# Feed-forward weights prepared during the last round of cross attention, and index rows in quarters, in a decoder layer

## The edit

The feed-forward weights are loaded into buffers that cross attention no longer needs in its last batch: `q[0]`, `off`, the pieces of batch 2. VectorE scales and rounds the three matrices between the four gathers of the last round, into the memory of the one-hot rows. TensorE transposes them ahead of the last transposes and of the output projection, and ScalarE copies them out. The largest magnitude of the first three batches is reduced after the last gather, that of the fourth batch at the start of feed forward. Apart from this, the index rows take 32 partitions for two heads where they took 64 for four, in four quarters of the partitions, and each of the two matmuls of a broadcast takes the 32 rows of its own quarter. `near` holds 10 blocks of 128 columns where it held 40, and the index rows take 32 transposes for each batch where they took 16.

```diff
+HP = 2
+NHP = H // HP
+Q = P // 4
@@ cross_attention, loads
+            sp.wait_ge(s_prod, UNITS * H * (XB - 1))
+            load_rows(0, "w_gate")
+            sp.wait_ge(s_i0b, XB)
+            load_rows(1, "w_up")
+            sp.wait_ge(s_sam, UNITS * H * (XB - 1))
+            sp.wait_ge(s_pieces, XB)
+            sp.dma_start(raw[2], dram["w_down"].rearrange("(t p) i -> p t i", p=P)).then_inc(s_raw[2], 16)
@@ broadcast
                 for hf in range(2):
-                    last = nc.tensor.matmul(bc[m % 2][:, hf * BANK:(hf + 1) * BANK],
-                                            near[:, HG * NK * (hg % 2) + NK * j + k, :],
-                                            i0T[:, hg // 2, hf * BANK:(hf + 1) * BANK], start=True, stop=True)
+                    row = Q * (2 * hf + hp % 2)
+                    last = nc.tensor.matmul(bc[m % 2][:, hf * BANK:(hf + 1) * BANK], near[row:row + Q, NK * j + k, :],
+                                            i0T[row:row + Q, hp // 2, :], start=True, stop=True, tile_position=(row, 0))
@@ transpose_i0
-                for g2 in range(NHG // 2):
+                for x in range(NHP // 2):
                     for t in range(TT):
-                        last = nc.tensor.transpose(dst[:, g2, t * P // 2:(t + 1) * P // 2].bitcast(BF16),
-                                                   i0b[:, t, 2 * g2:2 * g2 + 2, :].rearrange("p g r -> p (g r)"),
+                        rows_ = HEADS[t // 4]
+                        c = (x % 2 * BANK + t % 4 * P) // 2
+                        last = nc.tensor.transpose(dst[rows_, x // 2, c:c + P // 2].bitcast(BF16),
+                                                   i0b[:, t, 2 * x:2 * x + 2, :].rearrange("p g r -> p (g r)"),
                                                    identb[:, :])
@@ tensor, end of cross attention
-            for kind, i in LAST_UNITS:
+            unit("cT", XB - 1, 0)
+            pe.wait_ge(s_oh, NK * HEADS_ALL)
+            for n in range(2):
+                pe.wait_ge(s_whq, n + 1)
+                ...                              # 12 transposes
+            pe.wait_ge(s_whq, 3)
+            pe.wait_ge(s_whc, 2)
+            ...                                  # 14 transposes
+            for kind, i in LAST_UNITS[1:]:
                 unit(kind, XB - 1, i)
@@ scalar, end of cross attention: the five copies that stood in feed forward
@@ vector, end of cross attention
             softmax(ROUNDS - 1)
             weights(ROUNDS - 1)
-            for j in range(HG):
-                gather(ROUNDS - 1, j)
+            dve.wait_ge(s_sam, UNITS * HEADS_ALL)
+            for n, first in enumerate((0, 1, 3)):
+                quantise(n)
+                for j in range(first, (1, 3, HG)[n]):
+                    gather(ROUNDS - 1, j)
+            st.then(V.tensor_reduce(hidden.ytop[:, 0:1], y[:, 0:(XB - 1) * TT, :], AX.XY, ALU.max,
+                                    apply_absolute_value=True))
             for hf in range(2):
                 residual(XB - 1, hf)
@@ feed_forward: the weights' loads, transposes and copies go, three loads stay of ten
-            V.tensor_reduce(top[:, 0:1], y[:, :, :], AX.XY, ALU.max, apply_absolute_value=True).then_inc(s_top, 1)
-            dve.wait_ge(s_load, 16 * 10)
+            st.then(V.tensor_reduce(hidden.ytop[:, 1:2], y[:, (B - 1) * TT:B * TT, :], AX.XY, ALU.max,
+                                    apply_absolute_value=True))
+            V.tensor_reduce(top[:, 0:1], hidden.ytop[:, :], AX.X, ALU.max).then_inc(s_top, 1)
+            dve.wait_ge(s_load, 16 * 3)
             scales(0)
-            for n in range(3):
-                quantise(n)
```

More of the change, by code:

```diff
@@ L3 @@
 import concourse.bass as bass
+from dataclasses import dataclass
 import numpy as np
@@ L741 @@
 UNITS = TT // 2
-RG = 64
+HP = 2
+NHP = H // HP
+Q = P // 4
 SQUARE_STEP = 1.5 * 2.0 ** 28
@@ L776, in sample_order, with hidden_weights, sb @@
     return order + [(kind, XB - 1, i) for kind, i in LAST_UNITS]
+INNER = 704
+FULL = INNER // P
+TAIL = INNER - FULL * P
+IT = FULL + 1
+QMAX = 127.0
+@dataclass
+class Hidden:
+    wT: list
+    downT: object
+    wscale: list
+    winv: list
+    dscale: object
+    ytop: object
+def hidden_weights(nc, ctx):
+    def sb(name, shape, dt=F32):
+        return ctx.enter_context(nc.sbuf_tensor(name, shape, dt))
+    return Hidden([sb("gateT", [P, KT, INNER], BF16), sb("upT", [P, KT, INNER], BF16)], sb("downT", [P, IT, E], BF16),
+                  [sb("s_gate", [P, IT]), sb("s_up", [P, IT]), sb("s_down", [P, KT])],
+                  [sb("i_gate", [P, IT]), sb("i_up", [P, IT]), sb("i_down", [P, KT])],
+                  sb("dscale", [KT, P]), sb("y_top", [P, 2]))
 class Steps:
@@ L795, in then, with whole, cross_attention @@
         self.settle()
-def cross_attention(nc, dram, y, psum):
+def whole(ap):
+    return ap.bitcast(mybir.dt.int16).rearrange("p t (e w) -> p t e w", w=2)[:, :, :, 0]
+def cross_attention(nc, dram, y, psum, hidden):
     ctx = ExitStack()
@@ L834, in cross_attention @@
         kvt = sb("kvt", [P, 2, E])
-        pieces = [[sb(f"piece{n}_{m}", [P, H, 4, HD], BF16) for n in range(PIECES)] for m in range(2)]
+        piece_sets = [sb(f"pieces{n}", [P, PIECES, H, 4, HD], BF16) for n in range(2)]
+        pieces = [[piece_sets[m][:, n, :, :, :] for n in range(PIECES)] for m in range(2)]
         dx = [sb(f"dx{n}", [P, TT, HK]) for n in range(2)]
[L837 to L840, removed]
+        offs = sb("off", [P, 3, TT, HK])
+        off = [offs[:, n, :, :] for n in range(3)]
+        i0b = sb("i0b", [P, TT, NHP, Q], BF16)
+        i0T = sb("i0T", [P, NHP // 2, BANK], BF16)
+        near = sb("near", [P, HP * NK, P], BF16)
         onehot = sb("onehot", [P, 2, NK, S], BF16)
@@ L849, in cross_attention @@
         ctx2 = sb("ctx2", [P, TT, E])
+        spare = (XB - 1 + 1) % 2
+        raw = [q[spare][:, :, :].rearrange("p t e -> p (t e)")[:, 0:IT * E].rearrange("p (t e) -> p t e", e=E),
+               offs[:, :, :, :].rearrange("p n t k -> p (n t k)")[:, 0:IT * E].rearrange("p (t e) -> p t e", e=E),
+               piece_sets[spare][:, :, :, :, :].rearrange("p n h c d -> p (n h c d)").bitcast(F32)[:, 0:KT * INNER]
+               .rearrange("p (t i) -> p t i", i=INNER)]
+        spent = onehot[:, :, :, :].rearrange("p a k s -> p (a k s)")
+        whq = [spent[:, n * IT * E:(n + 1) * IT * E].rearrange("p (t e) -> p t e", e=E) for n in range(2)] + \
+            [spent[:, 2 * IT * E:2 * IT * E + KT * INNER].rearrange("p (t i) -> p t i", i=INNER)]
         s_const = sem("x_const_loaded")
+        s_raw = [sem("gate_loaded"), sem("up_loaded"), sem("down_loaded")]
+        s_whq = sem("weights_quantised")
+        s_wht = sem("weights_transposed")
+        s_whc = sem("weights_copied")
         s_in = sem("context_loaded")
@@ L932, in _, with load_rows @@
                 load_context(b + 1)
+            def load_rows(n, name):
+                full = FULL * P
+                sp.dma_start(raw[n][:, 0:FULL, :], dram[name][0:full].rearrange("(t p) e -> p t e", p=P))\
+                  .then_inc(s_raw[n], 16)
+                for half in range(2):
+                    sp.dma_start(raw[n][TAIL * half:TAIL * (half + 1), FULL, :], dram[name][full:INNER])\
+                      .then_inc(s_raw[n], 16)
+            sp.wait_ge(s_prod, UNITS * H * (XB - 1))
[5 more added lines that the diff above has]
+            sp.dma_start(raw[2], dram["w_down"].rearrange("(t p) i -> p t i", p=P)).then_inc(s_raw[2], 16)
         @block.tensor
@@ L964, in broadcast @@
                 b, h = divmod(n, H)
-                hg, j = divmod(h, HG)
+                hp, j = divmod(h, HP)
                 if h == 0 and k == 0:
@@ L1109, in _ @@
                     sample(n, u)
-            for kind, i in LAST_UNITS:
+            unit("cT", XB - 1, 0)
+            pe.wait_ge(s_oh, NK * HEADS_ALL)
+            T = nc.tensor
+            for n in range(2):
+                pe.wait_ge(s_whq, n + 1)
+                for kt in range(KT):
+                    for it in range(IT):
+                        r = P if it < FULL else TAIL
+                        last = T.transpose(psum[:, 2 * n + kt, :].bitcast(BF16)[:, it * P:it * P + r],
+                                           whq[n][0:r, it, kt * P:(kt + 1) * P], identb[0:r, 0:r])
+                last.then_inc(s_wht, 1)
+            pe.wait_ge(s_whq, 3)
+            pe.wait_ge(s_whc, 2)
+            for it in range(IT):
+                for t in range(KT):
+                    bank = psum[:, it // 4, :].bitcast(BF16)
+                    cols_ = slice(it % 4 * E + t * P, it % 4 * E + (t + 1) * P)
+                    if it < FULL:
+                        T.transpose(bank[:, cols_], whq[2][:, t, it * P:(it + 1) * P], identb[:, :])
+                    else:
+                        for half in range(2):
+                            T.transpose(bank[TAIL * half:TAIL * (half + 1), cols_], whq[2][:, t, FULL * P:INNER],
```

(77 more changed lines are left out.)

## The computation

```python
def _L0_xattn_ref(k, v, q, mask, ...):          # H = 16 heads of HD = 16, NK = 5 samples
    loc_x = jnp.mod(ref + off + loc, sign_lens[:, None, None, None])
    ix = ((loc_x / (key_len - 1) * 2.0 - 1.0 + 1.0) * key_len - 1.0) / 2.0
    x0 = jnp.floor(ix); dx = ix - x0; i0 = x0.astype(jnp.int32); i1 = i0 + 1
    sk = 0.5 * (w0 * _gather_pad0(Kh, i0) + w1 * _gather_pad0(Kh, i1))
    sv = 0.5 * (w0 * _gather_pad0(Vh, i0) + w1 * _gather_pad0(Vh, i1))
    attn = softmax(einsum('bhqd,bhqkd->bhqk', Qh / sqrt(HD), sk))
    ...

def _L0_ffn_ref(x, clip_x, clip_down, w_gate, w_up, w_down):   # 704 hidden columns
    def _act_fake_quant(x, clip_factor):
        scale = sigmoid(clip_factor) * max(abs(x)) / 127.0     # one maximum over all of x
        return clip(round(x / scale), -128.0, 127.0) * scale
    def _weight_fake_quant(w):
        scale = max(abs(w), axis=1, keepdims=True) / 127.0     # one scale for each row
        return clip(round(w / scale), -128.0, 127.0) * scale
    xq = _act_fake_quant(x, clip_x[0])
    gate = einsum('bsh,ih->bsi', xq, _weight_fake_quant(w_gate))
    up = einsum('bsh,ih->bsi', xq, _weight_fake_quant(w_up))
    h = _act_fake_quant(silu(gate) * up, clip_down[0])
    return einsum('bsi,hi->bsh', h, _weight_fake_quant(w_down))
```

## The kernel as it stood

| what | value |
|---|---|
| time, median of three runs (lowest to highest) | 2460.22 us (2457.2 to 2462.54) |
| the profiled execution's own time, and its span | 2463.07 us, 2461.4 us |
| TensorE, VectorE, ScalarE, GpSimd busy over the span | 77%, 64%, 38%, 48% |
| the blocks, us from the start of the span | self attention to 1562, cross attention to 2291, feed forward to 2461 |
| one-hot activations: number, mean, idle before them for a broadcast | 320, 1032 ns, 3.5 us in all |
| values copies of ScalarE (L1133): number, mean | 256, 444 ns |
| `near` at the start of cross attention: size, issue to landing | 1280 KB, 6.8 us |
| highest rate of that stretch of loads | 398 GB/s |

### One profiled run, no edit

One profiled execution on the slowest core, in us unless ns is written; L12 is line 12 of the kernel. 1 busy time (PEld: TensorE's weight loads), 2 busy tenths in 40 slices (PEclk: granted clock), 3 DMA queues, 4 the chain that ended last, 5 costly groups with the idle time before them and its releaser, 6 DMA issues. The chain is left out here.

```text
span 2461.4 us, 41207 instructions
## 1 busy us (share of the span) xinstructions
PE 1902.4 (77%) x16681; PEld 1118.9 (45%) x16815; DVE 1568.4 (64%) x2698; ACT 923.3 (38%) x1279; POOL 1170.1 (48%) x937
## 2 busy tenths in 40 slices
PE   6888878888878888888888888358687787785376
PEld 3444434444444444444444443235565565664232
DVE  6665656666656656656656643256877868775676
ACT  0222222222222222222222223046675665774275
POOL 0455435545534544554454556125546354545146
PEclk8999989999989999999999999679999899997686
DMA  6122112112221211221121120200000000000102
GB/s 206 27 50 54 40 50 61 46 37 61 46 55 48 52 44 40 50 54 39 45 59 40 42 48 23 70 1 7 2 2 7 2 2 2 2 2 1 40 1 69
DMA packets 57118, 93.98 MB, mean 38 GB/s; under 512 B 26592, under 2 KB 38880, under 8 KB 52448
## 3 DMA queue, kind: packets, MB, share of 16 engines
q1 hardware_dynamic: 47712, 91.06, 14.6%
q10 hardware_dynamic: 9216, 0.27, 0.2%
HBM read 53.02 MB, written 4.46 MB: 23 GB/s over the span
## 5 line engine op out<-in xcount | busy, mean ns | idle before, releaser
L713 POOL TENSOR_TENSOR acc<-acc,probs 128x1024 f32<-128x1024 f32 (+3 forms) x320 | 548.5, 1714 | 167.4 <-ACT probs L488 139.5
L488 ACT ACTIVATE probs<-psum 128x1024 f32<-128x1024 f32 (+3 forms) x384 | 290.5, 808 | 698.5 <-PE psum L394 698.5
L386 PE MATMUL psum<-operands 64*128 64x512 f32 (+3 forms) x1536 | 313.6, 516 | 70.5 <-DVE maxa L604 29.0
L1126 ACT ACTIVATE onehot<-psum 128x1024 bf16<-128x1024 f32 x320 | 321.8, 1032 | 3.5 <-PE psum L971 3.5
L990 PEld LDWEIGHTS psum<-piece,onehot 128*128 128x128 bf16 x7680 | 268.4, 100 | 108.8 <-ACT vs L1133 39.6
L990 PE MATMUL psum<-piece,onehot 128*128 128x64 bf16 x7680 | 279.0, 196 | 35.7 <-ACT vs L1133 29.5
L410 PE MATMUL psum<-probs,vals 128*64 128x512 f32 (+3 forms) x1536 | 298.2, 510 | 4.4 <-POOL probs L694 4.4
L604 DVE TENSOR_REDUCE maxa<-psum 128x2 f32<-128x1024 f32 (+3 forms) x256 | 258.9, 1022 | 63.3 <-PE psum L364 58.9
L694 POOL TENSOR_SCALAR_AFFINE_SELECT probs<-probs 128x256 f32<-128x256 f32 x256 | 133.0, 531 | 348.1 <-ACT probs L488 348.1
L1514 POOL TENSOR_TENSOR vs<-vs,wgt 128x1280 f32<-128x1280 f32 x64 | 155.0, 2421 | 235.1 <-DVE wgt L1376 235.1
L971 PE MATMUL psum<-i0T,near 128*128 128x512 bf16 x511 | 173.4, 405 | 95.4 <-ACT onehot L1126 79.3
(11 more groups left out here) (209 smaller groups left out, 3150.1 us busy)
## 6 DMA issues: line engine op xcount, KB each, us to landing
operands<-turned SPq DMA_DIRECT2D x124, 256.0 KB, 4.3
rden<-inverse_rows SPq DMA_DIRECT2D x64, 256.0 KB, 3.8
wqk<-in_wqk SPq DMA_DIRECT2D x16, 512.0 KB, 3.1
wv<-in_wv SPq DMA_DIRECT2D x16, 256.0 KB, 2.6
y<-in_x SPq DMA_DIRECT2D x1, 4096.0 KB, 20.2
wo<-in_wo SPq DMA_DIRECT2D x16, 256.0 KB, 2.6
out<-res SPq DMA_DIRECT2D x16, 256.0 KB, 2.1
xT<-in_xT SPq DMA_DIRECT2D x3, 1024.0 KB, 6.8
```

Source lines behind the costliest of these rows:

```text
L386: nc.tensor.matmul(dst[:, hh, 0:width], ops[n % 2][rows, 1, kt * P:(kt + 1) * P].bitcast(F32), ops[n % 2][rows, 0, a:a + width].bitcast(F3 ...
L488: nc.scalar.activation(probs[u % PBUF][:, :, 0:width], slot("s", n, u)[:, :, 0:width], ACT.Exp, scale=1.0 / D ** 0.5).then_inc(s_exp, 1)
L713: G.tensor_tensor(dst, dst, src, ALU.add).then_inc(s_acc, 1)
L1126: A.activation(onehot[:, n % 2, k, :], bc[m % 2], ACT.Relu).then_inc(s_oh, 1)
```

## On the chip

The kernel needs nearly the same time, 0.4% less.

| | time, median (lowest to highest) |
|---|---|
| before | 2459.72 us (2449.21 to 2462.89, 16 runs) |
| after | 2447.65 us (2441.8 to 2454.4, 16 runs) |

The ratio is 0.996, 95% interval 0.9948 to 0.9972: faster by 12 us on the medians and by 7 to 13 us by the interval, of 28 us forecast, and outside the range of 2419 to 2441 us. The profiled execution of after took 2448.8 us, span 2447.1 us, 14.3 us under the span of before. (That of before, 2463.07 us, lay 3.4 us over its median, that of after 1.2 us over its own, so the traces differ by 2 us more than the medians.)

A forecast was written before the change was run, and what follows sets the result against it. The prediction took a serial chain to set the time at the start of feed forward. Its terms, 22 - 2.5 + 2.4 + 6 = 28 us, gave 2432 us, range 2419 to 2441 us.

The forecast's parts named there:

- The start of feed forward: From the end of cross attention to the first gate matmul: 10 to 11 us, 22 us sooner.
- The last round: Last round of cross attention: 14 us of quantising partly fits VectorE's 2.7 us waits before gathers; cost 2.5 us.
- The three-batch maximum: End of cross attention: the 6.5 us maximum fits in the 9.97 us VectorE waits for the output projection.
- The smaller table of constants for the broadcasts: Start of cross attention: `near` shrinks by 960 KB, which at 398 GB/s gains 2.4 us.
- The heads: Cross attention heads: paired broadcast matmuls overlap, saving 64 us of TensorE; 7 us shows, less 1 us for extra transposes.
- way to slower: Heads: idler TensorE, clock at half for some 10% more of 680 us, 34 us lost, 2466 us; chance slower 0.02.

## Afterwards

### Why the prediction was right in direction and wrong in size

**The main cause.** The kernel became faster because the first gate matmul of feed forward comes 22.3 us sooner after cross attention (10.5 us for 32.8 us). It fell short of the forecast by what went wrong ahead of that. The traces of before and after differ by 14.3 us, 13.7 us less than the forecast 28 us. The largest part of that, 10.4 us, was lost in the last round of cross attention, from the last softmax weights to the end of the block: the forecast charged 2.5 us there, and the traces show 12.9 us (52.6 us for 39.7 us). 7.9 us were lost in the heads, and 4.3 us came back in feed forward. VectorE's scalings of the weights ran beside GpSimd's weighing of the values, and each waited for a running GpSimd instruction: six scalings took 11.85 us where they take 1.7 us alone.

Two runs show it. With all four gathers put ahead of the quantising, so that GpSimd was idle by then, the same six scalings took 349 ns each on the same buffer; the stretch stayed long (53.6 us), since the 14 us of quantising now stood behind the gathers. With the scalings moved to ScalarE and the order kept, the last gather came 6.3 us sooner and the stretch took 44.0 us, and the kernel took 2442.4 us, 5.2 us less than after. Of the 8.6 us that this stretch won, 2.3 us lay in the output projection, which ran at a granted clock of 1.00 for 0.60. So 6.3 us of the 10.4 us are shown to be VectorE's waits for GpSimd; the rest is not told apart.

The Trainium skill, "SBUF — State Buffer", section "Who interferes with whom", states that VectorE in a mode that uses both port pairs shares one pair with GpSimd, and that whoever issues first holds it for the whole instruction while the other blocks. The traces agree: 2076 ns (median) for 349 ns in the six scalings, 2.25 us for 0.96 us in the clip, and, with the scalings on ScalarE, 2.15 us for 1.54 us in GpSimd's add where VectorE's clip was first. It also states that on trn2 a `tensor_reduce` never contends; here the row maximum of the gate matrix took 1.74 us beside GpSimd, and 1.74 us with GpSimd idle when the gathers came first.

**The start of feed forward: right.** Forecast 22 us sooner from the end of cross attention to the first gate matmul; measured 32.8 to 10.5 us, 22.3 us. The durations of the rows were enough, as the chain is serial and the other engines are idle in it.

**The last round: the step that failed.** The prediction added up the quantising at its lengths from the start of feed forward, 14 us, and laid it into the waits of 2.7 us that VectorE has there for GpSimd, at a cost of 2.5 us. Those waits are the very time in which GpSimd runs. The stretch took 12.9 us more, and the last gather came 13.1 us later, not 2 us. The lengths came from a stretch where GpSimd was busy in the first 2.4 us only; and there a scaling of 128x6 values had taken 0.67 us for 0.17 us, a sign that the prediction passed over. A wait for another engine is free time only for instructions that don't themselves wait while that engine runs.

**The three-batch maximum: right.** Forecast: it fits in the time in which VectorE waits for the output projection. It took 6.54 us and ended 3.3 us before VectorE was wanted for the residual.

**The smaller table of constants for the broadcasts: right, and a little more.** Forecast 2.4 us less at the start of cross attention, measured 3.2 us in after and 2.9 us in the kernel before with only the index rows in quarters.

**The heads: wrong in sign.** Forecast, from matmuls on 64 rows that take half the time in pairs: the two matmuls of a broadcast overlap, 64 us of TensorE are saved, 6 us of them on the path. They do overlap: 0.39 us a pair for 0.59 us. With both on one quarter, so that they ran in line, the cycle of broadcast and sample took 1.51 us, 0.21 us more. But with the pair side by side the cycle stayed at 1.30 us, as before: the 0.21 us saved went into the two borders between quarter and full height, about 0.1 us at each. At the border ahead of a sample the trace shows its weights loaded 0.21 us ahead before and not ahead at all after. So at full clock TensorE got no time back. The step missed the borders: matmuls on 64 rows among their own kind did not show them.

The clock fell too, from 0.94 to 0.99 in the heads to 0.87 to 0.96. The prediction had this as its way to slower: half clock for some 68 us more, at a price of 34 us. The first half of that came true. By the clocks of the four stretches, TensorE ran at half clock for an estimated 54 us before and 120 us after, 66 us more. The price did not: by the trace of after the heads became only 1.9 us longer. At half clock a cycle takes 2.25 us (2.45 us before), four of them in a head are 9 us, and TensorE sets the pace over the 6.9 us that ScalarE needs. So a head is about 30% longer and not twice as long, and 66 us of it lose some 15 us, an estimate, and not 33 us. Why still less was lost is not shown.

With only the index rows in quarters the kernel took 3.8 us more than before, although its start was 2.9 us shorter, so the heads lost 6.7 us, more than the 1.9 us of after; single runs of one kernel lie up to 11 to 14 us apart here. The borders, the clock and the 64 more transposes of index rows were not told apart in them. Even without the borders little was to be had: with one of the two matmuls of each broadcast left out the kernel gained only 10.7 us.

The Trainium skill, "TensorE: Matmul & The Clock Gate", section "The mechanism", states that matmuls on different row groups run at the same time, which the pair agrees with, and that a weight load overlaps with running matmuls only where the row groups differ. Taken alone, the second rule would keep the loads of the kernel before from running ahead; its trace shows one 0.21 us ahead of its matmul, all on the full height, and the measurement decides. The same section adds that a load may also go ahead into the background weight buffer, which agrees with that row.

**The rest of feed forward: 4.3 us that no step had.** The three kernels with the short start of feed forward all took 132.5 to 132.9 us there; before, and before with only the index rows in quarters, took 137.0 and 136.9 us. In its first two stretches of 30 us the granted clock was 0.90 and 0.90 before, 0.95 and 0.94 after. But with one matmul left out of each broadcast, and nothing changed in feed forward, the clock was 0.96 and 0.92 and the stretch took 134.6 us. So a shorter wait ahead of it is not needed for a higher clock there, and why it rose stays open.

### What to carry to other kernels

Before laying VectorE work into the time in which it waits for GpSimd, sort it: the row maxima kept their length there (1.74 us), the scalings and the clip from SBUF to SBUF did not, and ScalarE's scalings took 585 to 600 ns each beside GpSimd. When matmuls are made smaller so that two run side by side, count the whole cycle with the matmuls around them: here two changes of height took back the 0.21 us that the pair saved. And price a change by which engine sets the pace, in both directions: 0.21 us less of TensorE in each broadcast was worth 11 us, and 0.21 us more cost 92 us, with a clock that fell along.

### What the hardware showed that was not expected

- A change between quarter and full height cost TensorE about 0.1 us each way: 0.31 us from the quarter pair to the sample and 0.99 us from the sample to the next pair, where 0.21 us for the pair and 0.88 us would have made 1.09 us. The loader sat idle for 0.23 us ahead of the sample, where full height behind full height loaded 0.21 us ahead.
- The granted clock fell with less TensorE work as well: 0.90 to 0.97 with one matmul left out of each broadcast, 0.87 to 0.96 with quarters, 0.94 to 0.99 before. It also fell with more: 0.66 to 0.87 with both matmuls on one quarter. What the chip answers to here stays open.
- An estimated 66 us more at half clock came with heads only 1.9 us longer.
